# A fused attention and mixture-of-experts kernel: where the shared experts' first layer stands in each step's order on TensorE and ScalarE

### Which function is being tuned?

```python
v, k, q = split(value, Wv), split(key, Wk), split(query, Wq)
attn = softmax(einsum('bhqd,bhkd->bhqk', q, k) / sqrt(HEAD_DIM))
att = einsum('bse,fe->bsf', out_of(attn, v), Wo) + bo
...
sh = gelu(einsum('nd,sdh->snh', xf, sw1) + sb1[:, None, :])
shared_out = (einsum('snh,shd->nd', sh, sw2) + sb2.sum(0)) / S
gates = xf @ router_w + router_b
topv, topi = top_k(gates, 2)          # routed experts follow, weighted by softmax(topv)
```

### What does the change do?

On TensorE the first layer of chunk n moves from the end of step s to the place right behind the scores. The second layer of chunk n-2 then stands between the output product of attention (`attended`) and the values. `gate_rows_out(0)` moves behind the first layer of the step. On ScalarE the two gelus come first in the step for chunks 0 and 1, and behind the copy of the transposed rows for the others; the load of the gelu table moves from step 16 to step 15. Functions are formed out of what stood in the loop; their content is the same.

```diff
                     act.wait_ge(h_psum, CHUNKS - CPG)
                 A.activation(x_hi[:, t % NX], xt_bank[t % 2][:, 0:D].rearrange("p (c n) -> p c n", c=C), ACT.Copy).then_inc(x3hi_done, 1)
 
-            for s in range(FIRST_CHUNK + CHUNKS):
-                if s % 2 == 0 and 2 <= s // 2 + 1 < NPAIR:
-                    queries(s // 2 + 1)
+            def shared_gelu(n):
+                act.wait_ge(h_psum, n + 1)
+                if n >= 2:
+                    act.wait_ge(hlo_done, n - 1)
+                bias = sb1T[:, n % CPG // HC, n % HC:n % HC + 1]
+                if n >= 2:
+                    act.wait_ge(y_psum, n - 1)
+                A.activation(h_hi[:, n % 2], h_bank[n % 2], ACT.Gelu, bias=bias).then_inc(hhi_done, 1)
+                A.activation(g[:, n % 2], h_bank[n % 2], ACT.Gelu, bias=bias).then_inc(g_done, 1)
+
+            def rows_over(s):
                 for t in x2T_at(s):
                     act.wait_ge(x2t_psum, x2T_at(s)[-1] + 1)
                     A.activation(x2T_of(t), psA[:, (t - x2T_at(s)[0]) * D:(t - x2T_at(s)[0] + 1) * D].rearrange("p (c n) -> p c n", c=C),
                                  ACT.Copy).then_inc(x2t_sb, 1)
+
+            for s in range(FIRST_CHUNK + CHUNKS):
+                n = s - FIRST_CHUNK
+                if 0 <= n < 2:
+                    shared_gelu(n)
+                if s % 2 == 0 and 2 <= s // 2 + 1 < NPAIR:
+                    queries(s // 2 + 1)
+                rows_over(s)
+                if n >= 2:
+                    shared_gelu(n)
                 if 3 <= s < NT + 3:
                     t = s - 3
                     act.wait_ge(ot_psum, t + 1)
@@ -627,19 +645,10 @@
                     shared_high(s - 3)
                 if s == NT - 2:
                     x_high(0)
-                if s == NT:
+                if s == NT - 1:
                     A.activation(warm[:], half[:], ACT.Gelu)
                     act.wait_ge(ld_small, 16 * 4)
-                n = s - FIRST_CHUNK
                 if n >= 0:
-                    act.wait_ge(h_psum, n + 1)
-                    if n >= 2:
-                        act.wait_ge(hlo_done, n - 1)
-                    bias = sb1T[:, n % CPG // HC, n % HC:n % HC + 1]
-                    if n >= 2:
-                        act.wait_ge(y_psum, n - 1)
-                    A.activation(h_hi[:, n % 2], h_bank[n % 2], ACT.Gelu, bias=bias).then_inc(hhi_done, 1)
-                    A.activation(g[:, n % 2], h_bank[n % 2], ACT.Gelu, bias=bias).then_inc(g_done, 1)
                     if n in (0, 7):
                         h = n // 7
                         act.wait_ge(gt_psum, h + 1)
...
-            for s in range(FIRST_CHUNK + CHUNKS):
-                if 2 <= s < NT - 1:
-                    scores(s + 1)
+            def rows_across(s):
                 for t in x2T_at(s):
                     pe.wait_ge(rows_done, t + 1)
                     pe.wait_ge(ot_sb, min(s - 3, NT))
@@ -1175,6 +1182,8 @@
                     for c in range(C):
                         last = T.transpose(psA[:, first + c * P:first + (c + 1) * P], row(t)[:, c * P:(c + 1) * P], ident[:])
                     last.then_inc(x2t_psum, 1)
+
+            def attended(s):
                 if 4 <= s < NT + 4:
                     t = s - 4
                     if t == 0:
@@ -1186,6 +1195,8 @@
                     for c in range(C):
                         last = T.matmul(psD[:, 0:D], OT[:, t % 2, c], WoT[:, c], start=(c == 0), stop=(c == C - 1))
                     last.then_inc(att_psum, 1)
+
+            def values(s):
                 if 3 <= s < NT + 3:
                     t = s - 3
                     pe.wait_ge(pt_sb, t + 1)
@@ -1199,6 +1210,8 @@
                             last = T.matmul(psA[own, D + c * P:D + (c + 1) * P], Vbd[:, t // TPB, c * P + CT * j:c * P + CT * (j + 1)],
                                             PT[:, t % 2, 4 * (j // 2) + 2 * c + j % 2], start=True, stop=True)
                     last.then_inc(ot_psum, 1)
+
+            def probs_across(s):
                 if 2 <= s < NT + 2:
                     t = s - 2
                     pe.wait_ge(probs_done, t + 1)
@@ -1211,37 +1224,48 @@
                     for j in range(NJ):
                         last = T.transpose(psP[:, j // 4, j % 4 * P:(j % 4 + 1) * P], Pr[:, t % NPR, 2 * j:2 * j + 2].rearrange("p h k -> p (h k)"), ident[:])
                     last.then_inc(pt_psum, 1)
+
+            def shared_hidden(n):
+                q, e, k = n // CPG, n % CPG // HC, n % HC
+                if n == 0:
+                    pe.wait_ge(shift_done, NT - 1)
+                if n < CPG and k == 0:
+                    pe.wait_ge(s_lo_done, PPE * e + 2)
+                if n % CPG == 0:
+                    pe.wait_ge(xlo_done, q + 1)
+                if n >= 2:
+                    pe.wait_ge(g_done, n - 1)
+                i = 0
+                for c in range(C):
+                    wc = slice(c * HF + k * P, c * HF + (k + 1) * P)
+                    for a, b in ((s_lo, xt_hi), (s_hi, xt_lo), (s_hi, xt_hi)):
+                        last = T.matmul(h_bank[n % 2], a[:, e, wc], b[:, q % 2, c], start=(i == 0), stop=(i == 3 * C - 1))
+                        i += 1
+                last.then_inc(h_psum, 1)
+
+            for s in range(FIRST_CHUNK + CHUNKS):
+                n = s - FIRST_CHUNK
+                if 2 <= s < NT - 1:
+                    scores(s + 1)
+                if n >= 0:
+                    shared_hidden(n)
+                rows_across(s)
+                attended(s)
+                if n >= 2:
+                    shared_out(n - 2)
+                values(s)
+                probs_across(s)
                 if s % 2 == 1 and 2 <= (s + 3) // 2 < NPAIR:
                     if s >= 4:
                         pe.wait_ge(x1_done, s - 3)
                     queries((s + 3) // 2)
 
-                n = s - FIRST_CHUNK
-                if n == 1:
-                    gate_rows_out(0)
-                if 0 <= n - 2 < CHUNKS - 2:
-                    shared_out(n - 2)
-                if 0 <= n < CHUNKS:
-                    q, e, k = n // CPG, n % CPG // HC, n % HC
-                    if n == 0:
-                        pe.wait_ge(shift_done, NT - 1)
-                    if n < CPG and k == 0:
-                        pe.wait_ge(s_lo_done, PPE * e + 2)
-                    if n % CPG == 0:
-                        pe.wait_ge(xlo_done, q + 1)
-                    if n >= 2:
-                        pe.wait_ge(g_done, n - 1)
-                    i = 0
-                    for c in range(C):
-                        wc = slice(c * HF + k * P, c * HF + (k + 1) * P)
-                        for a, b in ((s_lo, xt_hi), (s_hi, xt_lo), (s_hi, xt_hi)):
-                            last = T.matmul(h_bank[n % 2], a[:, e, wc], b[:, q % 2, c], start=(i == 0), stop=(i == 3 * C - 1))
-                            i += 1
-                    last.then_inc(h_psum, 1)
                 if n == 0:
                     pe.wait_ge(ld_small, 16 * 4)
                     pe.wait_ge(shift_done, NT)
                     gate_cols(0)
+                if n == 1:
+                    gate_rows_out(0)
                 if n == 7:
                     pe.wait_ge(x1_done, NT)
                     pe.wait_ge(slots_ready, 1)
```

### Where does the old version spend its time?

The page is one execution under the profiler, slowest core; times in us unless marked ns, Lnnn a source line. Parts: engine busy times, 40 slices in busy tenths (PEclk is TensorE's granted clock), DMA queues, the critical chain, the costliest instruction groups (busy, mean ns, idle before and its releaser), DMA issues.

```text
span 342.0 us, 7684 instructions
## 1 busy us (share of the span) xinstructions
PE 312.6 (91%) x2390; PEld 271.3 (79%) x2390; DVE 232.6 (68%) x474; ACT 216.3 (63%) x438; POOL 193.2 (56%) x235
## 2 busy tenths in 40 slices
PE   4989999999699899897999999999999999999980
PEld 2757667766477788786889988889999999999980
DVE  0759899889975568664766554767777677676630
ACT  1345668767875786554466555776697867768640
POOL 5518698899994278776700000323445647577573
PEclk9996999999999999998999999999999999999996
DMA  7970000016000663234966331555335556653353
GB/s 255 396 292 2 3 0 3 0 36 244 31 17 1 206 227 126 94 112 157 274 202 172 110 123 57 102 95 85 58 64 95 80 84 107 90 59 43 43 62 45
DMA packets 27766, 36.32 MB, mean 106 GB/s; under 512 B 8368, under 2 KB 22064, under 8 KB 27344
## 3 DMA queue, kind: packets, MB, share of 16 engines
q1 hardware_dynamic: 19984, 25.02, 23.2%
q0 software_dynamic: 7456, 10.04, 17.0%
q10 hardware_dynamic: 288, 0.79, 0.7%
HBM read 22.64 MB, written 13.19 MB: 105 GB/s over the span
## 4 chain that ended last, share of the span: by engine, by line
PE 73%; POOL 7%; ACT 6%; DVE 5%; issue 4%; DMA 3%; ACTq 0%; POOLq 0%; SPq 0%; DVEq 0%; another core or an unknown queue 0%
PE psS L1283 11%; PE psS L1238 10%; PE psP L1299 7%; PE psS L1144 4%; PE psP L1144 4%; PE psS L1330 4%; PE psS L1085 4%; PE psP L1303 4%; PE psP L1212 4%; PE psD L1066 3%; POOL Pr L479 3%; PE psP L1147 3%; PE psS L1147 2%; POOL out L516 2%; PE psP L1354 2%
## 5 line engine op out<-in xcount | busy, mean ns | idle before, releaser
L516 POOL DMA_INDIRECT out<-xres,meta x39 | 65.4, 1676 | 36.7 <-DMA out<-xres,meta 24.3
L937 DVE TENSOR_TENSOR h_lo<-g,h_hi 128x512 fp32r<-128x512 f32 x32 | 26.2, 820 | 36.6 <-ACT g L642 29.5
L641 ACT ACTIVATE h_hi<-psS,sb1T 128x512 fp32r<-128x512 f32 x32 | 22.0, 688 | 37.7 <-PE psS L1238 25.9
L479 POOL TENSOR_TENSOR Pr<-Pr,inv 128x1024 f32<-128x1024 f32 x16 | 30.5, 1903 | 14.4 <-DVE inv L926 14.3
L727 ACT ACTIVATE s_hi<-psS,b1c 128x256 fp32r<-128x256 f32 x60 | 25.5, 487 | 14.5 <-PE psS L1283 14.5
L1299 PE MATMUL psP<-w_lo,s_hi 128*128 x120 | 29.8, 282 | 0.0
L1299 PE MATMUL psP<-w_hi,s_hi 128*128 x120 | 29.7, 280 | 0.0
L1034 DVE TENSOR_TENSOR s_lo<-sraw,s_hi 128x512 fp32r<-128x512 f32 x30 | 20.7, 690 | 12.0 <-ACT sraw L730 10.4
L730 ACT ACTIVATE sraw<-psS,b1c 128x256 f32<-128x256 f32 x60 | 25.8, 500 | 0.0
L1238 PE MATMUL psS<-xt_hi,s_lo 128*128 128x512 f32 x64 | 25.6, 400 | 0.1
L1238 PE MATMUL psS<-xt_lo,s_hi 128*128 128x512 f32 x64 | 25.2, 394 | 0.0
(11 more groups left out here) (244 smaller groups left out, 1034.4 us busy)
## 6 DMA issues: line engine op xcount, KB each, us to landing
wraw<-in_w SPq DMA_DIRECT2D x16, 512.0 KB, 5.2
xg<-xg_d SPq DMA_DIRECT2D x15, 256.0 KB, 3.1
sraw<-in_sw SPq DMA_DIRECT2D x2, 1024.0 KB, 11.3
out<-xres SPq DMA_DIRECT2D x4, 512.0 KB
xres<-in_x SPq DMA_DIRECT2D x3, 512.0 KB, 8.0
xTs<-in_xT SPq DMA_DIRECT2D x3, 512.0 KB, 8.7
xg<-xg_d SPq DMA_DIRECT2D x9, 128.0 KB, 3.0
xg_d<-filler SPq DMA_DIRECT2D x8, 130.0 KB
```

Of the source, the lines that this page charges most:

```text
L479: pool.tensor_tensor(out=Pr[:, t % NPR], in0=Pr[:, t % NPR], in1=inv[:, t % 2].unsqueeze(2).to_broadcast([P, NH, L]), op=ALU.mult).then_in ...
L516: pool.indirect_dma_start(out, bass.IndirectOffsetOnAxis(ap=meta[:, n, 0:1].bitcast(U32), axis=0), y[:, n % NYB], None, compute_op=ALU.add ...
L641: A.activation(h_hi[:, n % 2], h_bank[n % 2], ACT.Gelu, bias=bias).then_inc(hhi_done, 1)
L937: V.tensor_tensor(out=h_lo[:, n % 2], in0=g[:, n % 2], in1=h_hi[:, n % 2].bitcast(F32), op=ALU.subtract).then_inc(hlo_done, 1)
```

### What were the times without the change?

| | |
|---|---|
| median of 3 runs | 343.63 us (341.06 to 345.03) |
| profiled execution: its own time, its span | 343.7 us, 342.0 us |
| mean granted TensorE clock | 0.977 |
| busy TensorE, VectorE, ScalarE, GpSimd | 91%, 68%, 63%, 56% of the span |
| chain of waits | TensorE 73%, GpSimd 7%, ScalarE 6%, VectorE 5% of the span |

### What was expected?

TensorE was taken to set the pace from 91 to 190 us, with only waits able to move. Terms 0.3 + 1.0 + 0.6 + 1.4 = 3.3 us were taken as 2.4 us: 346.0 us, range 341.5 to 349.5.

### What happened to the run time?

| | before | changed |
|---|---|---|
| median | 343.78 us (338.88 to 351.53, 10 runs) | 351.24 us (346.61 to 354.64, 10 runs) |
| profiled execution: its own time, its span | 343.7 us, 342.0 us | 347.72 us, 346.0 us |
| mean granted TensorE clock of that execution | 0.977 | 0.970 |

What follows compares the result with a forecast made beforehand.

Steps and rivals of the forecast that it cites:

- the likeliest class: Whole kernel: time within 1% of before, chance 0.49; faster by over 1% had 0.14, slower by over 1% 0.37.
- this stretch: 91 to 190 us, attention handing over to shared experts: TensorE busy 9 us or more in most stretches of 10 us.
- the handover: Step 16, chunk 0's first layer goes first: TensorE stands until about 95.4 us, waiting for the low part of x.
- the short waits of the next steps: After step 16, up to 113.5 us: about 2.9 us of waits to fill against 3.0 us; net 0 to 0.6 lost.
- The sum: Whole change: 0.3 + 1.0 + 0.6 + 1.4 = 3.3 us lost, taken as 2.4 us since parts may hide.
- the clock would fall: Behind TensorE's stand of over 4 us at step 16: a lower granted clock, estimated to cost 1 us.
- the second gelu comes into the loop: Steady part, ScalarE gap before 156.12 us: hidden bank must be free earlier, so the second gelu (0.68 us) costs 0.6 us.
- the second ranks product would wait 1.4 us more: Group ends: output product 7 stands behind one more first layer, delaying VectorE's output and then this product, 1.4 us.
- VectorE's greater slack: Strongest other side: slack removes waits at 135, 158 to 165 and 174 us, full clock at step 16: 340.5 us.

### Why the kernel became slower, and why the prediction was wrong

The main cause, and the only one that the runs single out, is the first layer of chunk 0 at the head of step 16; it makes about half of the loss. It needs `xt_lo`, the low part of the first 512 tokens, which VectorE finishes at 95.3 to 95.4 us in both kernels. In the old place TensorE came to it at 95.4 us with everything else of the step done. In the new place TensorE stood from 91.08 to 95.52 us in front of it, with the step's other 3 us of work behind it in program order, and then ran at a granted clock of 0.50 to about 100.3 us. With this one step put back, on TensorE and ScalarE, the kernel took 346.99 us instead of 351.24: ratio 1.010 to the kernel before instead of 1.020. Where chunks 8 to 10 had the old order too, the step made the same difference, 349.27 against 346.19 us. With matmuls that nobody reads put into this wait and into the one before the second ranks product, the clock stayed whole behind both, and the kernel took 348.25 us.

The other half, 1.0% or 3.5 us, comes with the new order of the later chunks, and where in them is not shown. With the new order kept for chunks 1 to 10 alone the ratio was 1.002 (344.38 us), with the new order from chunk 11 on it was 1.006 (344.56 us), and the intervals of the two overlap. One thing that the traces show there: ScalarE stands for 2.8 to 6.4 us somewhere between 150 and 167 us, in every one of them. In the old order TensorE's next work, a second layer, needs only the first of the two gelus behind the gap; in the new one the first layer needs the bank free, so both.

The forecast was 346.0 us, slower, within 341.5 to 349.5; the measured 351.24 us lies above the range, and the likeliest class that it gave, within 1%, was wrong. Step by step:

- That TensorE bounds this stretch and that only waits can move: right. Its busy time is 313.1 us against 312.6.
- That TensorE would stand until about 95.4 us at the handover: right, 95.52.
- That the short waits of the next steps would pay back the 3.0 us of work pushed behind the wait but for 0 to 0.6 us: this is the step that failed. Nothing was won back. Chunk 1's first layer began at 102.91 us against 98.17 with step 16 alone put back, and chunk 10's at 138.60 against 133.89: 4.7 us later at both, of which 0.5 us stood before step 16 already. The sum had 2.9 us of short waits up to 113.5 us; behind step 16 the trace of before has 1.8 us of them (0.47, 0.18, 0.22 and 0.94). The new order took some of them away and brought others: 0.64 us before the values product at 106.29, and 0.20, 0.54 and 0.54 us from 118.93 to 126.52, where row transposes wait for ScalarE, whose row copies now stand behind two gelus. That is 1.9 us up to chunk 10, where before had 1.8. In the measured times putting step 16 back was worth 1.0%, 3.5 us, where this term and the clock had 1.3 us.
- That the clock would fall and cost 1 us: right in kind and about right in size. To the values product the changed kernel took 4.79 us from the first matmul of chunk 0, and 3.41 us where added matmuls kept the clock whole: 1.4 us.
- That the second gelu comes into the loop and costs 0.6 us at ScalarE's gap: right for the gelu itself, as TensorE restarted 1.32 us behind the start of the first gelu with the new order and 0.74 us with the old one. The term left out the clock: at gaps of 5.62 and 5.55 us the wait was 3.48 us with the new order and 2.48 us with the old, and only the longer one took the clock down, to 0.83 over ten microseconds. Whether this is most of what the later chunks cost is open: the new order from chunk 11 on cost 0.6% alone, and 0.8% on top of that for chunks 1 to 10, both known to about 0.5% only.
- That the second ranks product would wait 1.4 us more: right in the trace, 2.92 us against 1.47. But it is no part of the loss that can be measured: with chunks 8 to 10, the steps around it, put back the wait was 1.5 us and the ratio 1.019 instead of 1.020; with step 16 put back it was 1.010, whether chunks 8 to 10 were put back too or not. What is won there is lost at ScalarE's gap some 20 us later.
- That VectorE's greater slack might give 340.5 us: it did not. With the same matmuls done, the changed kernel was 7.5 us behind at 152.27 us (before: 144.76) and 4.3 us behind at 180.62 us (before: 176.33), because the kernel before had its own longest waits in between. That is why one pair of traces would have put the loss at 4 us.

What stays open: why ScalarE stands before a gelu whose inputs are there (3.66 us before, 2.83 to 6.42 us in the other traces), and hence why so much of any lead or delay is evened out there. It was not tried. Open too is how the half that is not the handover's is shared out among the chunks from 1 on.

Correction of the sum in one line: the handover about 3.5 us, the new order of all later chunks together another 3.5 us; each is known to about 1.7 us only, by the interval of the kernel with step 16 alone put back.

### What carries over to other kernels?

An instruction moved to the head of an in-order engine's step moves its wait in front of all that used to fill the time; look up when the last of its inputs is ready, and ask whether the work behind it in the order could have run meanwhile. A wait of several microseconds on TensorE is to be priced with the lower clock behind it, which here made 3.4 us take 4.8; if it can't be taken away, matmuls whose output nobody reads keep the clock up. A wait made shorter on TensorE is worth its time only if no later gap of another engine takes it back: undo it alone and see.

### What did the runs show of the hardware that was not expected?

- TensorE's clock fell to 0.50 behind a wait of 2.52 us in the kernel before and stayed at 1.00 behind one of 2.48 us in the kernel with the new order for chunks 1 to 10. It also fell behind waits of 2.63, 2.92, 3.48, 3.60, 4.43 and 5.75 us, and stayed behind 2.28 us.
- Matmuls added to a wait made the changed kernel quicker: 17 of them before chunk 0, about 4.2 us, and 12 more before the ranks product, 348.25 us against 351.24.
- ScalarE left gaps of 3.66, 3.53, 5.62, 6.42, 5.55 and 4.95 us before a gelu in six of the traces, and for all but the first 1.0 us of any of them the gelu's inputs were there. No row names their cause.
